# A decoder layer on one core: y summed transposed, SyncE's order of q's and k's parts, and scatters in halves

### What is the reference?

```python
# x (4, 512, 512), ctx (4, 512, 256)
x = x + attn(layernorm(x))          # BitLinear q, k, v, o: 16 heads of 32, causal
# state-space branch, per batch; 512 channels, 16 states
u, delta, Bm, Cm = ...              # from ctx: convolution, silu, softplus
def step(state, xs):
    d_t, B_t, C_t, u_t = xs
    state = state * jnp.exp(d_t[..., None] * A) + (d_t * u_t)[..., None] * B_t[:, None, :]
    return state, jnp.einsum('ben,bn->be', state, C_t)
y = scan(step) + D[None, :, None] * u
y = y * silu(z)                     # z = layernorm(x), rows as they are: y is (channel, time)
x = x + swapaxes(y, 1, 2)
# 8 experts, top 2 of softmax, silu(gate) * up, down, weighted and summed per token
x = x + moe(layernorm(x))
```

### What does the change do?

y is summed transposed: for each state, four transposing matmuls with a 128x128 piece of hC stationary and the identity moving add hC's transpose into the bank, and D u is added in the same way. y then lies with time on partitions, so the join transposes silu(z) alone and DVE multiplies it, read from PSUM, by y. SyncE writes q's parts at step 5 instead of 7 and k's at 8 instead of 9, and reads them back at 7 and 10 instead of 9 and 11. Each tile's rows are added to the output by two indirect DMAs of half a row, each with its own semaphore; the row ids are kept for both halves, and a slot's row has one more column.

```diff
 MAX_STEP = [[0, 1], [2, 3, 4], [5, 6], [7, 8], [9, 10], [11, 12], [13, 14, 15]] + [[]] * 9
 AT_STEP = [[i for i in range(16) if 8 + i // 2 == n] for n in range(NST)]
 DT_STEP, Q_STEP, K_STEP = 1, 3, 5
-PARTS_OUT = {7: 0, 9: 1}
-PARTS_IN = {9: 0, 11: 1}
+PARTS_OUT = {5: 0, 8: 1}
+PARTS_IN = {7: 0, 10: 1}
 HEAD_STEP = [12, 14, NST, NST + 2]
 VALUE_LAG = 2
 WARM_MAX, WARM_T = 0, 0
...
                         out=slots_x, out_offset=bass.IndirectOffsetOnAxis(ap=slot[:, j, t:t + 1], axis=0),
                         in_=j_n4[:, t % 4], in_offset=None).then_inc(sc_done[t % 4], 16)
 
+            out_h = out.rearrange("t (h c) -> (t h) c", h=2)
+
             def rows_home(j):
                 pool.wait_ge(id_done, j + 3)
                 pool.wait_ge(e_dev, j + 3)
-                pool.indirect_dma_start(out=out, out_offset=bass.IndirectOffsetOnAxis(ap=ids[:, j:j + 1], axis=0),
-                                        in_=e_y[:, j % 2], in_offset=None, compute_op=ALU.add).then_inc(d_ey[j % 2], 16)
-                pool.wait_ge(d_ey[j % 2], 16 * (j // 2 + 1))
-                pool.sem_inc(y_home, 1)
+                for half in range(2):
+                    if j:
+                        pool.wait_ge(d_ey[half], 16 * j)
+                    if j and half:
+                        pool.sem_inc(y_home, 1)
+                    pool.indirect_dma_start(out=out_h, out_offset=bass.IndirectOffsetOnAxis(ap=ids[:, half, j:j + 1], axis=0),
+                                            in_=e_y[:, j % 2, half * EH:(half + 1) * EH], in_offset=None,
+                                            compute_op=ALU.add).then_inc(d_ey[half], 16)
 
             pool.sem_inc(y_home, 2)
             for b in range(NB):
...
                 pe.wait_ge(hC_done, it * NST + n + 1 + NCC)
                 if n == 0:
                     pe.wait_ge(y_ev, it + 1)
-                mm(ps_y[:], identF[:], hC[:, n % NHC], start=n == 0, stop=n == NST - 1,
-                   skip_group_check=True).then_inc(y_acc, 1)
+                for t in range(TB):
+                    last = mm(ps_y[:, t * P:(t + 1) * P], hC[:, n % NHC, t * P:(t + 1) * P], identF[:],
+                              start=n == 0 and t == 0, stop=n == NST - 1, is_transpose=True, skip_group_check=True)
+                last.then_inc(y_acc, 1)
 
             def scores(it, m):
 
...
                         accumulate(it - 1, NST + n - LAG)
                     if n == LAG + 1:
                         pe.wait_ge(Du_done, it + 1)
-                        mm(ps_y[:], identF[:], pT[:, 2], start=False, stop=False, skip_group_check=True)
+                        for t in range(TB):
+                            mm(ps_y[:, t * P:(t + 1) * P], pT[:, 2, t * P:(t + 1) * P], identF[:], start=False, stop=False,
+                               is_transpose=True, skip_group_check=True)
                     if n == DT_STEP:
 
                         pe.wait_ge(o_ev, it * HG + 1)
...
 
             def gate_t(b, tiles):
                 for t in tiles:
-                    pe.wait_ge(j_gate, b * TB + t + 1)
-                    pe.wait_ge(j_gated, b * TB + (t - 1 if t == 3 else 1))
+                    pe.wait_ge(j_silu, b * TB + t + 1)
+
+                    pe.wait_ge(j_gate, b * TB + (t - 1 if t == 3 else 1))
                     for k in range(KT):
                         last = nc.tensor.transpose(ps_z[t % 3][:, k * P:(k + 1) * P], j_z[:, t, k * P:(k + 1) * P],
                                                    identF[:])
...
                 v.scalar_tensor_tensor(out=nmean[:], in0=mv[:, :, 0], scalar=-1.0, in1=rstd[:], op0=ALU.mult,
                                        op1=ALU.mult).then_inc(j_nm2, 1)
 
-            def gated(b):
-
-                for t in range(TB):
-                    dve.wait_ge(j_silu, b * TB + t + 1)
-                    apart(dve, dve_steps)
-                    v.tensor_tensor(j_z[:, t], j_z[:, t], uy[:, b * TB + t], ALU.mult).then_inc(j_gate, 1)
+            def gated(b, quantised):
+
+                dve.wait_ge(j_quant, quantised * TB)
+                dve.wait_ge(j_silu, b * TB + TB)
+                apart(dve, dve_steps)
                 for t in range(TB):
                     dve.wait_ge(j_zt, b * TB + t + 2)
-                    apart(dve, dve_steps)
+                    v.tensor_tensor(j_g[:], ps_z[t % 3][:], uy[:, b * TB + t], ALU.mult).then_inc(j_gate, 1)
+                    dve.wait_ge(j_gate, b * TB + t + 2)
                     part = xa[:, bass.ts(b, TB), t * P:(t + 1) * P]
-                    v.tensor_tensor(part, part, ps_z[t % 3][:].rearrange("p (t c) -> p t c", t=TB),
-                                    ALU.add).then_inc(j_gated, 1)
-                dve.wait_ge(j_gated, b * TB + TB + 1)
+                    own.link(v.tensor_tensor(part, part, j_g[:].rearrange("p (t c) -> p t c", t=TB), ALU.add))
                 stats(b, j_stats2)
 
             def router_mean(b):
...
                 apart(dve, dve_steps)
                 own.mark(v.tensor_tensor(w_tile[:, bass.ds(j, 1)], w_part[:, c, 0:1], w_part[:, c, 1:2], ALU.add))
                 apart(dve, dve_steps)
-                v.scalar_tensor_tensor(out=ids[:, bass.ds(j, 1)], in0=e_x[:, c, EMPTY:EMPTY + 1],
-                                       scalar=empty_t[:, bass.ds(j, 1)], in1=e_x[:, c, TOKEN:TOKEN + 1],
-                                       op0=ALU.mult, op1=ALU.add).then_inc(id_done, 1)
+                for half in range(2):
+                    ins = v.scalar_tensor_tensor(out=ids[:, half, bass.ds(j, 1)], in0=e_x[:, c, EMPTY:EMPTY + 1],
+                                                 scalar=empty_t[:, bass.ds(j, 1)],
+                                                 in1=e_x[:, c, TOKEN + half:TOKEN + half + 1], op0=ALU.mult, op1=ALU.add)
+                ins.then_inc(id_done, 1)
 
             def act(j, c):
                 dve.wait_ge(e_silu, j + 1)
```

More of the change, by code:

```diff
@@ L42 @@
 LAST = TILES - 1
-EW = E + 5
-TOKEN, EMPTY, SECOND, WEIGHT = range(E, E + 4)
+EW = E + 6
+TOKEN, EMPTY, SECOND, WEIGHT = E, E + 2, E + 3, E + 4
+EH = E // 2
 EPS = 1e-5
@@ L49 @@
 CHUNKS = 3 * NE
-FRONT_DVE, JOIN_DVE = 27, 25
+FRONT_DVE, JOIN_DVE = 27, 29
 ALU = mybir.AluOpType
@@ L190, in decoder_layer @@
         j_m = at("j_m", 144 * KB, [P, 2, E], F32)
+        j_g = at("j_g", 144 * KB, [P, E], F32)
         xa = at("xa", 152 * KB, [P, TT, E], F32)
@@ L252, in decoder_layer @@
         j_n4 = at("j_n4", 198 * KB + 768, [P, 4, EW], F32)
-        ids = at("ids", 207 * KB + 128, [P, TILES], I32)
+        ids = at("ids", 206 * KB + 896, [P, 2, TILES], I32)
         tile_f = at("tile_f", 207 * KB + 320, [P, TILES], F32)
@@ L274, in decoder_layer @@
         tef = take("tef", [P, TILES], F32, 192)
-        meta = take("meta", [P, TT, EW - E], F32, 320)
+        meta = take("meta", [P, TT, EW - E], F32, 384)
         w_tile = take("w_tile", [P, TILES], F32, 192)
@@ L332, in decoder_layer @@
         main_done = sem("main_done")
-        d_jx, j_used, j_quant, j_tr, j_trev, j_proj, j_x1, j_stats, j_rstd, j_silu, j_zt, j_gate, j_gated = map(
+        d_jx, j_used, j_quant, j_tr, j_trev, j_proj, j_x1, j_stats, j_rstd, j_silu, j_zt, j_gate = map(
             sem, ("d_jx", "j_used", "j_quant", "j_tr", "j_trev", "j_proj", "j_x1", "j_stats", "j_rstd",
-                  "j_silu", "j_zt", "j_gate", "j_gated"))
+                  "j_silu", "j_zt", "j_gate"))
         j_stats2, j_rstd2, j_nm2, j_norm, j_nt, j_ntev, j_lg, j_lgev = map(
@@ L519, in _ @@
             for c in range(2):
-                sp.wait_ge(d_ey[c], 16 * ((TILES + 1 - c) // 2))
+                sp.wait_ge(d_ey[c], 16 * TILES)
         @block.gpsimd
@@ L1271, in _ @@
             v = nc.vector
-            for free, count in ((scan_done, NDB), (dBu_dve, NDV), (o_ev, 2), (j_x1, 2), (j_gated, 1), (j_used, 1),
+            for free, count in ((scan_done, NDB), (dBu_dve, NDV), (o_ev, 2), (j_x1, 2), (j_gate, 1), (j_used, 1),
                                 (j_lgev, 1), (e_trev, 1), (e_act, 2), (e_atev, 1), (e_dev, 2)):
@@ L1280, in _ @@
             own.link(v.memset(zeros[:, E:EW], 0.0))
-            v.memset(zeros[:, EMPTY:EMPTY + 1], 1.0).then_inc(zeroed, 1)
+            v.memset(zeros[:, TOKEN + 1:EMPTY + 1], 1.0).then_inc(zeroed, 1)
             v.tensor_copy(identF[:], c_sq[:, 0])
@@ L1531, in _ @@
                 quantise(b + 1)
-                gated(b)
+                gated(b, b + 2)
                 residual(b + 1, range(2))
@@ L1540, in _ @@
             own.ended(NB - 1)
-            gated(NB - 1)
+            gated(NB - 1, NB)
             router_mean(NB - 1)
@@ L1601, in _ @@
             own.mark(v.memset(meta[:, :, EMPTY - E], 0.0))
-            own.link(v.tensor_scalar(meta[:, :, 0], tile_no[:, 0:TT, 0], float(P), pad_p[:, 0:1], ALU.mult, ALU.add))
+            own.link(v.tensor_scalar(z16[:], tile_no[:, 0:TT, 0], float(P), pad_p[:, 0:1], ALU.mult, ALU.add))
+            for half in range(2):
```

(3 more changed lines are left out.)

### What does the profiler show before the change?

The page is one execution under the profiler, slowest core; times in us unless marked ns, Lnnn a source line. Parts: engine busy times, 40 slices in busy tenths (PEclk is TensorE's granted clock), DMA queues, the critical chain, the costliest instruction groups (busy, mean ns, idle before and its releaser), DMA issues.

```text
span 1309.9 us, 24976 instructions
## 1 busy us (share of the span) xinstructions
PE 995.4 (76%) x5667; PEld 606.4 (46%) x5721; DVE 924.6 (71%) x1688; ACT 634.5 (48%) x1131; POOL 714.7 (55%) x561
## 2 busy tenths in 40 slices
PE   2474888888997888889878988844620299999995
PEld 1231455545554555456545654533420166666663
DVE  4996877887789778977797788577767344444442
ACT  3666556655665566556655565444438322222221
POOL 0003877897889788978897888200018322222221
PEclk9777799999999999999999999877755599999998
DMA  9941778878887787678868786454184334444443
GB/s 339 283 106 46 212 234 231 238 206 239 239 219 215 240 238 223 207 242 241 221 210 241 230 223 199 163 189 173 52 278 153 122 73 80 80 80 80 80 81 40
DMA packets 139641, 237.34 MB, mean 181 GB/s; under 512 B 15089, under 2 KB 40177, under 8 KB 139617
## 3 DMA queue, kind: packets, MB, share of 16 engines
q1 hardware_dynamic: 131440, 218.38, 56.9%
q0 software_dynamic: 8176, 18.70, 7.2%
HBM read 195.16 MB, written 41.86 MB: 181 GB/s over the span
## 4 chain that ended last, share of the span: by engine, by line
PE 44%; DVE 22%; issue 14%; POOL 7%; DMA 5%; ACT 4%; SPq 2%; DVEq 1%; ACTq 0%; POOLq 0%
PE bank L1064 8%; PE bank L1021 7%; PE bank L1242 6%; PE bank L1224 5%; PE bank L1225 5%; DVE mx L1417 5%; DVE h L1398 4%; POOL slots_x L623 3%; POOL hC L576 2%; PE bank L1049 2%; PE bank L1212 2%; PE bank L1052 2%; DVE dBu L1380 1%; DVE f_cv L1331 1%; PE bank L1157 1%
## 5 line engine op out<-in xcount | busy, mean ns | idle before, releaser
L576 POOL TENSOR_TENSOR hC<-h,Cs 128x512 f32<-128x512 f32 x256 | 337.0, 1323 | 88.3 <-issue 37.6
L1398 DVE TENSOR_TENSOR_SCAN h<-bank,dBu 128x512 f32<-128x512 f32 x256 | 307.6, 1210 | 12.2 <-ACT bank L772 11.8
L1021 PE MATMUL bank<-hC,identF 128*128 128x512 f32 x512 | 288.9, 653 | 8.4 <-ACT uy L760 8.4
L772 ACT ACTIVATE bank<-delta,negA 128x512 f32 (+1 forms) x256 | 175.6, 686 | 198.9 <-DVE h L1398 194.8
L630 POOL DMA_INDIRECT out<-e_y,ids x39 | 60.8, 1558 | 209.1 <-DMA out<-e_y,ids 127.3
L821 ACT ACTIVATE pT<-bank,cqk 128x512 f32<-128x512 f32 (+3 forms) x256 | 132.7, 525 | 81.5 <-PE bank L1052 59.6
L569 POOL TENSOR_TENSOR dBu<-du,Bs 128x512 f32<-128x512 f32 x128 | 162.2, 1268 | 12.0 <-DMA Bs<-bc_rows 7.5
L1064 PEld LDWEIGHTS bank<-vf,pT 128*128 128x128 f32 x1280 | 166.8, 191 | 1.7 <-issue 0.5
L1064 PE MATMUL bank<-vf,pT 128*128 128x33 f32 x1280 | 165.0, 265 | 0.9
L1224 PE MATMUL bank<-wg,e_xT 128*128 x468 | 141.0, 314 | 0.0
L1225 PE MATMUL bank<-wu,e_xT 128*128 x468 | 140.9, 314 | 0.0
(11 more groups left out here) (243 smaller groups left out, 1772.4 us busy)
## 6 DMA issues: line engine op xcount, KB each, us to landing
Bs<-bc_rows SPq DMA_DIRECT2D x256, 256.0 KB, 4.4
Cs<-bc_rows SPq DMA_DIRECT2D x256, 256.0 KB, 4.5
slots_x<-zeros SPq DMA_DIRECT2D x1, 10081.5 KB, 51.7
e_x<-slots_x SPq DMA_DIRECT2D x39, 258.5 KB, 3.6
q_st<-q_parts SPq DMA_DIRECT2D x64, 128.0 KB, 3.9
k_st<-k_parts SPq DMA_DIRECT2D x64, 128.0 KB, 4.2
wg<-in_wg_t SPq DMA_DIRECT2D x8, 704.0 KB, 9.1
wu<-in_wu_t SPq DMA_DIRECT2D x8, 704.0 KB, 9.2
```

The lines of the kernel that those rows point to most:

```text
L576: nc.gpsimd.tensor_tensor(hC[:, n % NHC], h[:, n % NH], Cs[n % NCC][:], ALU.mult).then_inc(hC_done, 1)
L772: nc.scalar.activation(ps_dA[(n + 2) % NDA][:], delta[:, nx % 2], ACT.Exp, scale=negA[:, nx % NG, (n + 2) % NST:(n + 2) % NST + 1]).then_i ...
L1021: mm(ps_y[:], identF[:], hC[:, n % NHC], start=n == 0, stop=n == NST - 1, skip_group_check=True).then_inc(y_acc, 1)
L1398: v.tensor_tensor_scan(h[:, n % NH], ps_dA[n % NDA][:], dBu[:, n % NDB], 0.0, ALU.mult, ALU.add).then_inc(scan_done, 1)
```

### How fast was the old version?

| what | us |
|---|---|
| median of three runs | 1317.13 (1316.03 to 1322.8) |
| profiled execution | 1311.85, span 1309.9 |
| busy: PE, DVE, ACT, POOL | 995.4, 924.6, 634.5, 714.7 |
| main loop | from about 130 to about 832 |
| experts | from about 1036 to the end |
| one scatter into the output, issue to landing, median | 5.3 |

### What was predicted before the run?

The prediction took the main loop as a coupled chain with no engine full, PE, DVE and waits each holding a part. It summed 1317 - 37 - 8 - 2 = 1270 us and said 1272 us, range 1245 to 1300.

### Did it help?

Change in run time: -3.4%.

The changed kernel takes 1271.95 us (median of four runs, 1268.26 to 1272.38), against 1318.45 us for the kernel before: a ratio of 0.9658, with a 95% interval of 0.9618 to 0.9697. The spans of the two profiled executions are 1309.9 and 1270.3 us, 39.6 us apart; the medians lie 46.5 us apart, as the profiled execution of the kernel before, 1311.85 us, was shorter than each of the four behind its median (1316.03 to 1322.8).

The account below looks back on a forecast made before the run.

Parts of the forecast that it names:

- PE's cost of a step of y's sum falls from 1.13 to 0.66 us: Main loop: a step's accumulation of y costs PE 1.13 us; four fp32 128x128 transposes, priced from the experts, cost 0.66 us.
- PE's work in a turn falls by 8 us: Main loop: 0.47 us less PE work, times 17, is 8 us a turn, leaving PE about 30.5 us.
- Only part comes home, as DVE and POOL stand close below: Main loop: POOL's and DVE's own 36 to 38 us lie close below the turn's time; PE partly waits for DVE's maxima.
- The loop gains 37 us by y's sum and 8 us by SyncE's order: Main loop: y's accumulation on the chain shrinks 40%, -37 us; earlier q and k parts cut load waits, -8 us.
- Experts gain nearly nothing by half scatters, 2 us at the end: Experts: freeing the scatter chain gains nearly nothing while PE is the limit; only the last scatter's wait shortens, -2 us.
- The way to slower, half scatters that don't overlap: Experts: each half needs 5.3 us, a tile 10.6 instead of 6.5; about 1430 us; chance of slower by over 0.5% 0.05.
- The join comes out about even: Join: its changed waits and the second row-id operation were claimed to come out about even, with no term in the sum.

### Why was the prediction right?

The time came out as forecast, 1271.95 us against 1272 us, and the main loop as forecast in total, but not in its division between the two edits. The main cause is that y's transposed sum takes work from TensorE (PE), which set the pace of the main loop, and that SyncE's new order keeps the next limit, late rows of B, from taking the gain back. The number that shows the first: with the whole change and only a matmul of zeros per step to give PE its work back (from 32.2 to 38.7 us a turn; 37.8 before), the turn went from 41.0 to 44.4 us, and the loop from 662.2 to 719.3 us, against 708.4 us before the change. The numbers that show the second: the loop took 687.4 us with y's sum alone, 705.8 us with SyncE's order alone, and 662.2 us with the whole change. The times say the same: with y's sum alone 0.8% less than before, with the order alone and with the half scatters alone no change beyond the interval, with all three 3.4% less.

- **PE's cost of a step of y's sum falls from 1.13 to 0.66 us:** right, 0.67 us (170.5 us for 256 steps). The Trainium skill says in Perfetto Trace Analysis, section Transposes, that a transposition should be issued as a transpose and not as a standard matmul, since a transpose skips the arithmetic. The trace shows only something near it: the 1.13 us were a matmul of 512 columns that did not transpose, and no run here has a transposition issued as a standard matmul.
- **PE's work in a turn falls by 8 us:** right for y's sum, too much for PE. By the rows of five turns, the matmuls of y and D u fell from 95.2 to 56.3 us, by 7.8 us a turn; PE's whole busy time fell from 37.8 to 32.2 us, by 5.6 us. The rest of PE's work grew: V's projection, which the change doesn't touch, took 1.60 or 1.91 us in the turns looked at, where it had taken 1.06. The mean granted clock over the loop was 0.96 to 0.97 in the three kernels with the old sum (before, the order alone, the half scatters alone), and 0.90 to 0.92 with the transposed sum (alone, in the whole change, and there with a matmul of zeros). So the clock fell along with the new sum; the forecast had no term for that, and why it fell stays open.
- **Only part comes home, as DVE and POOL stand close below:** right. In the half of the turn with attention's values PE was busy 20.96 of 21.56 us, and the half came down to 19.67 us; in the half in which DVE finds the maxima, PE lost 3.0 us of work and the half 0.4 us. PE's wait for the maxima rose from 20.3 to 34.7 us in five turns.
- **The loop gains 37 us by y's sum and 8 us by SyncE's order:** the total was right, 46.2 us against 45, and the division was wrong. This is the step that failed: two terms were added as if each could be had alone. With y's sum alone the loop gave 21.0 us, with the order alone 2.6 us, and the other 22.6 us came only when both were there. Before the change, DVE's 22.8 us of waiting for rows of B in five turns cost nothing: with the order alone they fell to 6.1 us and five turns took 218.67 us instead of 218.68, while DVE's wait for PE's scores rose from 7.2 to 16.4 us, so PE was the later of the two. Once PE was faster, the same wait (25.0 us in five turns with y's sum alone, up to 5.01 us at once) fell on the path; the loop was 25.2 us longer than with the whole change, about half of the gain.
- **Experts gain nearly nothing by half scatters, 2 us at the end:** mis-sized. With the half scatters alone the experts took 239.1 us instead of 243.7, and the tail 12.6 us instead of 13.9: 5.9 us. The scatters' chain and PE's work on a tile were close in length, and with the half scatters PE stood still for 1.6 of the experts' 239.1 us instead of 4.9 of 243.7; POOL's idle time for landings went from 127.3 to 83.2 us. With the whole change and a matmul of zeros the experts took 241.6 us, so 2 to 5 us of the experts' time is what the runs show.
- **The way to slower, half scatters that don't overlap:** didn't come. A half takes 3.8 us from issue to landing where a whole one took 5.3, and the second is issued 1.9 us behind the first.
- **The join comes out about even:** wrong. It took 11.8 us more. The granted clock in its middle batches was 0.61 to 0.67 instead of 0.75, and a join left as it was, in the run with the half scatters alone, took 6.0 us more at 0.67 to 0.68; so about half of the loss needs no change of the join. The new form itself adds some 4 us in the last batch, 2.1 of them in DVE's wait for silu(z), which rose from 0.99 to 3.10 us. Keeping PE's transposes back until they make one stretch of work brought neither clock nor time back: 1275.45 us. What lowers the clock there stays open.

That the time agrees to 0.1 us is luck. The terms came to 47 us; the spans lie 39.6 us apart, as the join's 11.8 us are only in part made up by the experts and the tail (4.5 us better than forecast) and the loop (1.2 us better). The medians lie 46.5 us apart, since the profiled execution of the kernel before, 1311.85 us, was faster than those behind its median of 1318.45 us; and executions of that kernel taken beside later runs had medians of 1313.46 and 1316.59 us.

### What carries over to other kernels?

A wait that the profile shows on an engine may be hidden behind another engine of nearly equal pace: removing most of DVE's wait for rows of B gave nothing in five turns by itself, and 25.2 us of the loop (687.4 to 662.2) once PE had less work. So when two limits lie close together, price a change of both together, and don't add up what each would give alone. Where an engine is thought to set the pace, give it back the work that was taken, with nothing else changed: if the time returns, that engine's work is what set it.

### What did the runs show of the hardware that was not expected?

- A matmul of zeros with 32 rows and 512 columns of bf16, added into y's bank at each step, cost PE 6.6 / 16 = 0.41 us of busy time (0.42 us by its own rows in five turns), nearly twice the 0.22 us expected of it.
- With two such matmuls a step, in one execution of 1409.12 us (the shortest of the four took 1382.69), two of the turns in the loop took 68 us, beside turns of 45 us with the same instructions. In one of the two the granted clock was 0.50, the lower level of 1.2 GHz, from 490 to 530 us, while PE was busy 9.8 to 10.0 of each 10 us: a full PE did not have the full clock there. In that turn PE was busy 64.23 us at a mean clock of 0.60, in the one ahead of it 40.41 us at 0.96.
- An unchanged join had a mean granted clock of 0.67 to 0.75 in its second and third batches in three kernels, and took 106.5 to 112.5 us.
- The mean granted clock over the loop was 0.96 to 0.97 with y summed by plain matmuls in three kernels, and 0.90 to 0.92 with y summed by transposes (that alone, the whole change, and the whole change with one matmul of zeros a step). V's projection, the same 16 matmuls a turn in all of them, had a median of 219 ns a matmul in the first three and 314 ns in the others.
